# Layer 2 of a graph network: norm and projection in one block, and where its leaky step runs

### Which function is being tuned?

```python
# layer 1: state-space scan over the nodes
dt = softplus(dbc[:, :8] @ w_dt + b_dt)
dA = exp(dt[:, :, None] * A[None])
dBu = dt[:, :, None] * B[:, None, :] * u[:, :, None]
hst = dAt * hst + dBut            # per step; output hst @ Ct

# layer 2: attention with 8 heads of 16 features, n = 2048
h = relu(layernorm(x))
h = (h @ W.T).reshape(n, H, D)
a_src = einsum('nhd,hd->nh', h, attn_src)
a_dst = einsum('nhd,hd->nh', h, attn_dst)
attn = a_src[:, None, :] + a_dst[None, :, :] + adj[:, :, None] * edge_W[:, 0] + edge_b
attn = where((adj > 0)[:, :, None], attn, -inf)
attn = where(attn >= 0, attn, 0.2 * attn)      # the leaky step
attn = softmax(attn, axis=1)
h_out = einsum('ijh,jhd->ihd', attn, h)
```

### Which lines change?

In the scan of layer 1, VectorE forms the first dBu, which GpSimd formed before; its order of sums in the first softplus is another. In layer 2, norm, transposes and projection are one block. The weights W and the attention vectors are multiplied once (W^T att), and 16 columns of the product stand beside W^T, so that one product of 144 columns per block gives V and both logit terms; the rows that go to DRAM come from hT directly. In attention 3 of 7 units have their leaky step on VectorE, where it was 3 of 8.

```diff
--- before.py
+++ after.py
@@ -713,6 +713,10 @@
                     pool.wait_ge(s_du, q + 1)
                     for n in range(DS):
                         g = q * DS + n
+                        if g == 0:
+                            continue
+                        if g == 1:
+                            pool.wait_ge(s_dBu, 1)
                         pool.wait_ge(s_bc[g % BR], 16 * (g // BR + 1))
                         if g >= 2:
                             pool.wait_ge(s_scan, CB * (g - 1))
@@ -956,15 +960,18 @@
                 v.wait_ge(s_one, 1)
                 v.tensor_scalar(sz[:, :, :], sz[:, :, :], -1.0, 1.0, ALU.mult, ALU.add).then_inc(s_one, 1)
                 v.wait_ge(s_one, 2)
+                v.tensor_tensor(sz[:, :, :], e[:, :, :], sz[:, :, :], ALU.add).then_inc(s_sp, 1)
+                v.wait_ge(s_sp, 1)
+                v.wait_ge(s_relu, CB)
+                v.tensor_tensor(dt[:, 0], dt[:, 0], sz[:, :, :], ALU.add).then_inc(s_sp, 1)
+                v.wait_ge(s_sp, 2)
                 v.wait_ge(s_ln, 1)
-                v.tensor_tensor(e[:, :, :], e[:, :, :], sz[:, :, :], ALU.add).then_inc(s_sp, 1)
-                v.wait_ge(s_sp, 1)
-                v.tensor_tensor(l[:, :, :], l[:, :, :], e[:, :, :], ALU.add).then_inc(s_sp, 1)
-                v.wait_ge(s_sp, 2)
-                v.wait_ge(s_relu, CB)
                 v.tensor_tensor(dt[:, 0], dt[:, 0], l[:, :, :], ALU.add).then_inc(s_dt, 1)
                 v.wait_ge(s_dt, 1)
                 v.tensor_tensor(du[:, 0], dt[:, 0], u[:, :, :], ALU.mult).then_inc(s_du, 1)
+                v.wait_ge(s_du, 1)
+                v.wait_ge(s_bc[0], 16)
+                v.tensor_tensor(dBu[:, 0, :, :], du[:, 0], row(bc[:, 0, :], CB), ALU.mult).then_inc(s_dBu, 1)
 
                 def scan(g):
...
@@ -1142,92 +1149,170 @@
 def layer2_project(k, w, V, ad, srcn, nd_rows, of_heads, pick):
 
     with ExitStack() as ctx:
+        FW = D + 2 * H2
...
             @block.sync
             def _(sp):
+                sp.dma_start(WX[:, 0:D], k.io["L2_WT"]).then_inc(s_w, 16)
+                for n in w:
+                    sp.dma_start(w[n][:, :], k.io[n] if len(k.io[n].shape) > 1 else k.io[n].partition_broadcast(P)).then_inc(s_w, 16)
                 sp.dma_start(k.x_kept, k.x[:, :, :]).then_inc(k.s_x_kept, 16)
-                sp.wait_ge(s_asc, 4)
-                sp.dma_start(nd_rows, asr[:, :]).then_inc(s_ass, 16)
+                sp.wait_ge(s_ndc, NC)
+                sp.dma_start(nd_rows, ndS[:, :]).then_inc(s_nds, 16)
+                sp.wait_ge(s_w, 16 * LOADS)
                 sp.wait_ge(k.s_x_kept, 16)
-                sp.wait_ge(s_ass, 16)
-
-            tp = k.ps(pctx, "l2_tp", [P, 4, CH])
-            vp = k.ps(pctx, "l2_vp", [P, 3, CH])
-            ap = k.ps(pctx, "l2_ap", [P, NB, 2 * H2])
+                sp.wait_ge(s_nds, 16)
 
             @block.tensor
+
+                def turn(c):
+                    if c >= 2:
+                        pe.wait_ge(s_hT, c - 1)
+                    for b in range(4 * c, 4 * c + 4):
+                        pe.wait_ge(s_h, b + 1)
+                        pe.transpose(tr[:, c % 2, ds(b % 4 * P, P)], h[:, b, :], k.ident[:, :]).then_inc(s_tr, 1)
+
+                def project(c):
+                    pe.wait_ge(s_hT, c + 1)
+                    pe.wait_ge(s_wx, 2)
+                    if c >= 2:
+                        pe.wait_ge(s_vc, c - 1)
+                        pe.wait_ge(s_ndc, c - 1)
+                    pe.matmul(nd[0:H2, c % 2, :], WN[:, :], hT[:, ds(c * CH, CH)], start=True, stop=True).then_inc(s_ndp, 1)
+                    for b in range(4 * c, 4 * c + 4):
+                        pe.matmul(vp[:, c % 2, b % 4 // 2, ds(b % 2 * FW, FW)], hT[:, ds(b * P, P)], WX[:, :], start=True, stop=True).then_inc(s_v, 1)
+
+                pe.wait_ge(s_w, 16 * LOADS)
+                pe.transpose(nd[:, 0, 0:D], WX[:, 0:D], k.ident[:, :]).then_inc(s_wt, 1)
+                turn(0)
+                pe.wait_ge(s_wc, 1)
                 pe.wait_ge(s_att, 3)
-                for c in range(NC):
-                    pe.wait_ge(s_h2Tc, c + 1)
-                    pe.matmul(tp[0:H2, c, :], att[:, 2 * H2:], h2T[:, ds(c * CH, CH)], start=True, stop=True).then_inc(s_asp, 1)
-                for b in range(NB):
-                    pe.wait_ge(s_h2Tc, b // 4 + 1)
-                    pe.matmul(ap[:, b, :], h2T[:, ds(b * P, P)], att[:, 0:2 * H2], start=True, stop=True).then_inc(s_a, 1)
+                pe.matmul(nd[:, 1, 0:3 * H2], W[:, :], att[:, :], start=True, stop=True).then_inc(s_wa, 1)
+                for c in range(1, NC + 1):
+                    if c < NC:
+                        turn(c)
+                    project(c - 1)
 
             @block.scalar
             def _(act):
-                for c in range(NC):
...
+                act.preload_act_table(ACT.Sqrt)
+
...
+                def keep(c):
+                    act.wait_ge(s_tr, 4 * c + 4)
+                    act.activation(hT[:, ds(c * CH, CH)], tr[:, c % 2, :], ACT.Copy).then_inc(s_hT, 1)
+
+                def keep_nd(c):
+                    act.wait_ge(s_ndp, c + 1)
+                    act.activation(ndS[:, ds(c * CH, CH)], nd[0:H2, c % 2, :], ACT.Copy).then_inc(s_ndc, 1)
+
+                deviation(0)
+                for c in range(NC + 2):
+                    if c + 1 < NC:
+                        deviation(c + 1)
+                    if c < NC:
+                        act.wait_ge(s_sh, c + 1)
+                        for b in range(4 * c, 4 * c + 4):
+                            act.activation(h[:, b, :], k.x[:, b, :], ACT.Relu, bias=k.shift[:, b:b + 1], scale=k.rstd[:, b:b + 1]).then_inc(s_h, 1)
+                    if c == 0:
+                        act.wait_ge(s_wt, 1)
+                        act.activation(W[:, :], nd[:, 0, 0:D], ACT.Copy).then_inc(s_wc, 1)
+                    if 1 <= c <= NC:
+                        keep(c - 1)
+                    if c >= 2:
+                        keep_nd(c - 2)
...
+
+                def scaled(c):
+                    v.wait_ge(s_std, c + 1)
+                    scale_and_shift(v, mv, std, k.rstd, k.shift, c, s_rs, c, s_sh)
+
+                def attention_weights():
+                    v.wait_ge(s_w, 16 * LOADS)
+                    first = w["L2_eW"][:, :]
+                    v.scalar_tensor_tensor(weak[:, :], first, -1.0, first, ALU.mult, ALU.max).then_inc(s_ph, 1)
+                    for n, name in enumerate(("L2_src", "L2_dst")):
+                        v.tensor_scalar(att[:, ds(n * H2, H2)], w["head_mask"][:, :], w[name][:, 0:1], None, ALU.mult).then_inc(s_att, 1)
+                    v.wait_ge(s_ph, 1)
...
+                def turned_weights():
+                    v.wait_ge(s_wa, 1)
+                    v.tensor_copy(WX[:, D:], nd[:, 1, 0:2 * H2]).then_inc(s_wx, 1)
+                    v.tensor_copy(WN[:, :], nd[:, 1, ds(2 * H2, H2)]).then_inc(s_wx, 1)
+
...
+                def keep_V(c):
+                    v.wait_ge(s_v, 4 * c + 4)
+                    both = vp[:, c % 2, :, 0:2 * FW].rearrange("p q (r f) -> p q r f", f=FW)
+                    for q in range(2):
+                        v.tensor_copy(Vv[:, ds(4 * c + 2 * q, 2), :, 0:HD], both[:, q, :, 0:D].rearrange("p r (h d) -> p r h d", d=HD))
+                    v.tensor_copy(srcn[:, chunk_of(c), :].rearrange("p (q r) h -> p q r h", q=2), both[:, :, :, ds(D, H2)])
+                    v.tensor_copy(ad[:, chunk_of(c), :].rearrange("p (q r) h -> p q r h", q=2), both[:, :, :, ds(D + H2, H2)]).then_inc(s_vc, 1)
+
+                moments(v, k.x, st, mv, 0, s_st, 0, s_mv)
+                scaled(0)
+                attention_weights()
+                moments(v, k.x, st, mv, 1, s_st, 1, s_mv)
+                scaled(1)
+                moments(v, k.x, st, mv, 2, s_st, 2, s_mv)
+                scaled(2)
+                turned_weights()
+                moments(v, k.x, st, mv, 3, s_st, 3, s_mv)
+                scaled(3)
                 v.memset(V[:, NB * H2 * VW:], 0.0)
                 v.memset(Vv[:, :, :, HD:VW], 1.0)
-                for c in range(4):
-                    v.wait_ge(s_v, 4 * c + 4)
-                    v.tensor_copy(Vv[:, 4 * c:4 * c + 4, :, 0:HD], vp[:, c % 3, :].rearrange("p (b h d) -> p b h d", h=H2, d=HD)).then_inc(s_vc, 1)
-                v.wait_ge(s_a, NB)
-                v.tensor_copy(srcn[:, :, :], ap[:, :, 0:H2])
-                v.tensor_copy(ad[:, :, :], ap[:, :, H2:])
+                keep_V(0)
+                per_head()
+                for c in range(1, NC):
+                    keep_V(c)
 
 
 def layer2_maxima(k, w, ad, srcn, rows, of_heads, cj, bj):
@@ -1400,7 +1485,7 @@
 
 
     with ExitStack() as ctx:
-        LEAKY_ON_VECTOR = (0, 0, 1, 0, 0, 1, 0, 1)
+        LEAKY_ON_VECTOR = (0, 1, 0, 1, 0, 0, 1)
         PR, XR, ER, BR = 3, 3, 3, 3
         NU = H2 * UNITS
         ND0 = k.sb(ctx, "l2_ND", [P, N])
```

(71 more changed lines are left out.)

### What did one profiled run look like?

How to read it: one execution, slowest core, us unless ns; L and a number is a source line. 1 busy time by engine, 2 the same in 40 slices (tenths; PEclk the granted TensorE clock), 3 DMA queues, 4 the chain that set the end, 5 groups by cost and what they waited for, 6 DMA issues and landing times. The chain is left out here.

```text
span 1877.1 us, 19818 instructions
## 1 busy us (share of the span) xinstructions
PE 1483.1 (79%) x6620; PEld 617.2 (33%) x6700; DVE 1432.4 (76%) x1659; ACT 1227.5 (65%) x1424; POOL 214.8 (11%) x112
## 2 busy tenths in 40 slices
PE   6998878776677786577777787766977669999996
PEld 4674323332232223222222222223532143433333
DVE  5335379999749999799898989877756757788874
ACT  6665666664469996599999999962118824444432
POOL 0000058877200000000000000011001100000000
PEclk9999989999889998799999999996989979999998
DMA  8105422222222220444444444423446325555541
GB/s 313 72 1 203 180 67 73 66 66 73 78 82 85 90 90 23 146 142 169 164 158 155 159 168 160 144 82 113 171 157 212 113 101 169 165 171 168 169 134 45
DMA packets 84668, 239.24 MB, mean 127 GB/s; under 512 B 10627, under 2 KB 16910, under 8 KB 80718
## 3 DMA queue, kind: packets, MB, share of 16 engines
q1 hardware_dynamic: 84566, 237.96, 38.1%
HBM read 201.03 MB, written 36.90 MB: 127 GB/s over the span
## 5 line engine op out<-in xcount | busy, mean ns | idle before, releaser
L1485 PE MATMUL l_acc<-l_E,l_V 128*32 128x512 f32 x1024 | 136.4, 604 | 98.5 <-ACT l_E L1528 71.1
L1519 ACT ACTIVATE l_ps<-l_X,l_ad,l_per_head 128x1024 f32<-128x1024 f32 x160 | 193.6, 1211 | 20.0 <-DVE l_X L1555 4.7
L2390 ACT ACTIVATE l_U<-l_ps,l_e 128x1024 f32<-128x1024 f32 x96 | 106.9, 1114 | 136.8 <-PE l_ps L2290 136.8
L2301 PE MATMUL l_acc<-l_W,l_hW 128*128 128x512 f32 x384 | 186.0, 607 | 12.5 <-DVE l_W L2441 6.1
L1308 ACT ACTIVATE l_t<-l_masked,l_ad 128x1024 bf16<-128x1024 f32 x180 | 181.1, 1259 | 0.0
L979 DVE TENSOR_TENSOR_SCAN l_hs<-l_dA,l_state,l_dBu 128x512 f32<-128x512 f32 x128 | 157.1, 1271 | 16.4 <-POOL l_dBu L719 7.5
L1530 ACT ACTIVATE l_E<-l_ps 128x1024 f32<-128x1024 f32 x160 | 161.3, 1008 | 8.7 <-PE l_ps L1474 8.7
L2441 DVE TENSOR_TENSOR l_W<-l_U,adjT 128x1024 f32<-128x1024 f32 x96 | 117.5, 1224 | 60.9 <-ACT l_U L2390 60.4
L1562 DVE SCALAR_TENSOR_TENSOR l_ps<-adjT,l_per_head,l_X 128x1024 f32<-128x1024 f32 x96 | 124.1, 1292 | 46.9 <-ACT l_E L1528 41.5
L719 POOL TENSOR_TENSOR l_dBu<-adjT,l_bc 128x1024 f32<-128x1024 f32 x64 | 150.5, 2359 | 54.5 <-DVE l_hs L979 39.6
L1474 PE MATMUL l_ps<-l_BT,ident_b 128*128 128x512 bf16 x496 | 150.2, 382 | 0.8
(11 more groups left out here) (370 smaller groups left out, 2652.1 us busy)
## 6 DMA issues: line engine op xcount, KB each, us to landing
l_BT<-adj_masks SPq DMA_DIRECT2D x128, 512.0 KB, 3.3
l_mk<-l_masks SPq DMA_DIRECT2D x96, 512.0 KB, 3.6
adjT<-in_adjT SPq DMA_DIRECT2D x16, 1024.0 KB, 6.7
l_bc<-l_b_rows SPq DMA_DIRECT2D x64, 256.0 KB, 3.1
l_masks<-l_mk SPq DMA_DIRECT2D x32, 512.0 KB, 3.7
adj_bf<-l_adj_b SPq DMA_DIRECT2D x32, 256.0 KB, 2.0
adj_masks<-l_mask SPq DMA_DIRECT2D x16, 512.0 KB, 2.9
l_BT<-l_masks SPq DMA_DIRECT2D x16, 512.0 KB, 3.9
```

The costliest lines, as they stand in the source:

```text
L1485: mm = pe.matmul(acc[ds(c * 32, 32), :], V[:, ds((jb * H2 + h) * VW, 32)], E[:, (2 * G + c // 2) % ER, ds(c % 2 * CH, CH)], start=jb == 0, ...
L1519: act.activation(ps[:, g % PR, :, :].rearrange("p q c -> p (q c)"), X[:, g % XR, :], ACT.Prelu, bias=ad[:, jb, h:h + 1], scale=of_heads["e ...
L2301: mm = pe.matmul(acc[:, q, :], hW[:, jb, :], W[:, g % 2, ds(q * CH, CH)], start=jb == 0, stop=jb == NB - 1, skip_group_check=True)
```

### What were the times without the change?

| what | value |
|---|---|
| median of 3 runs | 1879.42 us |
| the profiled execution's time | 1878.91 us |
| its span | 1877.1 us |
| busy over the span: PE, DVE, ACT, POOL | 1483.1, 1432.4, 1227.5, 214.8 us |
| norm and projection of layer 2, first load (501.94) to the first load of the maxima (531.71) | 29.8 us |
| first scan instruction, start | 249.20 us |
| attention, 775 to 1250 us: PE, DVE, ACT busy | 371.2, 422.4, 448.2 of 475.0 us |
| the same stretch, granted TensorE clock | 1.00 |
| Prelu (L1519), mean of one | 1211 ns |
| Exp of a unit on ScalarE (L1530) / on VectorE (L1528) | 1008 / 1190 ns |
| X of a unit on ScalarE (L1555) / leaky step on VectorE (L1562) | 1220 / 1292 ns |

### What happened to the run time?

New time over old: 0.9971, so close to no change.

The changed kernel takes 1875.94 us (median of 20 runs, 1872.14 to 1880.6), the kernel before 1882.64 us (20 runs): ratio 0.9971, 95% interval 0.9962 to 0.9979, so 5.5 us less (4.0 to 7.2) by the ratio; the two medians lie 6.7 us apart. Forecast were 18 us less.

What follows compares the result with a forecast made beforehand. The prediction took ScalarE to set attention's pace and VectorE to bound the scan. From 1879.4 us it took 13 (attention), 4 (norm and projection) and 2 (scan's start): 1860.4, say 1861 us, range 1853 to 1871.

Steps and rivals of the forecast that it cites:

- 16 us in attention by its steady rate: Layer 2 attention: 1.821 us a unit with the old share, 1.759 with the new, so 16 us less over 256 units.
- I take back 3 us: Attention: VectorE's copy and division once per head and the little play of three PSUM buffers cost 3 us of the gain.
- That ScalarE sets the pace in the steady state: Layer 2 attention: ScalarE, busy 448.2 of 475.0 us, sets the pace; VectorE is busy 422.4 us.
- VectorE would be nearly full without being the bound: Attention: VectorE's busy time grows from 422 to about 439 us in a stage of about 459 us, almost full.
- Norm and projection, 4 us less: Layer 2 norm and projection, 29.8 us: saved barrier, copies and products, against waits of about 5 us; 4 us less.
- The scan's start, 2 us less: Layer 1 scan: first sum during the logarithm, VectorE's 1.22 us product for GpSimd's 2.33; 2 us less, and it stays.
- The way to the other side: Attention: VectorE becomes the bound, stage grows 10 us, the rest gives back 4: 1885 us; chance of slower 0.04.
- the 13 us of the forecast: Attention: net gain of the new share, 16 us by the unit prices with 3 us taken back.

### Why was the prediction wrong?

The forecast was 1861 us, with a range of 1853 to 1871; the kernel took 1875.94 us, 5.5 us under the kernel before and not 18.

The main cause: attention goes through eight heads, and at each of the seven changes of head TensorE must wait for VectorE to copy the finished sums out of the one accumulator (the PSUM tile in which the products of E, the Exps, with V are summed over a head); with three leaky steps in seven on VectorE this copy comes later, behind more of VectorE's work in its one queue. TensorE then waits 20.5 us in all for it where it was 10.6, its clock falls from 2.4 to 1.2 GHz for a few us at six of the seven changes, and ScalarE, which sets the pace, waits 25.3 us for its PSUM where it was 9.9. These 15.4 us eat the 16 us that the new share gives in the steady state. With VectorE's copy moved one unit (128 x 1024 logits) earlier in its program and nothing else altered, the kernel took 1855.2 us, and attention 456.0 us in place of 476.0. With the new share alone put into the kernel before, the same waits came (24.9 us) and the kernel took 1882.7 us, level with the kernel before.

Point by point:

- The step that failed: the forecast gave the new share 16 us in attention by its steady rate, then said "I take back 3 us" for VectorE's copies and divisions and the little play of three PSUM buffers. The term named the right instruction and was mis-sized: in its place stand 15.4 us more of ScalarE's waits for TensorE, and 1.7 us for VectorE's X. It named the copies as work of VectorE, not what stands behind a copy: TensorE's first product of the head, the shift behind that product in TensorE's order (it adds shift and mask to the next unit's PSUM), and the Exp that waits for it. The trace of the kernel before showed this chain already, in 6.7 us of ScalarE's waits at the seven changes of head (0.95 us at each).
- That ScalarE sets the pace in the steady state, at 1.821 us a unit with the old share and 1.759 with the new: right. Measured between like instructions of the steady state, 1.816 and 1.753 us. The forecast that VectorE would be nearly full without being the bound was right too: it was busy 435.1 of 472.0 us, and stayed so (435.1 of 452.0) in the kernel with the early copy.
- That TensorE's clock would stay where it was in attention, at a granted clock of 1.00, was taken for granted. Its mean fell to 0.97 over the stage. With twelve products of zeros ahead of each wait for the copy it stayed up at the changes of head, and attention took 469.7 us in place of 476.0: by that run 6.3 us of the loss are the clock's.
- Norm and projection, 4 us less: 5.6 us. VectorE's wait for the weights did hold up ScalarE (5.04 us), as said, and the first rows of h came 4.1 us later in the stretch (forecast: about 5). The rows for DRAM were stored 4.7 us earlier in it all the same; which of the saved barrier, products and copies gave how much was not measured.
- The scan's start, 2 us less: 2.2 us up to the first scan. Whether all of it stays through the scan is not settled: from first to last scan instruction the profile of the change took 242.7 us and that of before 241.2, while other profiles with the same scan took 239.4 to 242.5. Up to the start of attention the two parts together keep 7.2 of their 7.8 us.
- The way to the other side, VectorE as the bound at about 1.88 us a unit (a figure that the forecast does not work out): it did not come, as the steady rate was 1.753 us. What came is a path that the forecast did not name.

With the old share of 3 in 8 put back, the changed kernel took 1876.3 us, so the measured gain is that of the scan's start and the projection. With the copy moved one unit earlier under both shares, 3 in 7 took 1855.2 and 3 in 8 took 1867.8 us: 12.6 us, close to the 13 us of the forecast. The new share needed the copy moved, and the forecast took the copy's place in the program as harmless.

The Trainium skill says (PSUM — Partial Sum Buffer, "Engine vs sequencer instructions") that the queues of ScalarE, VectorE and GpSimd are strictly first in, first out, and that products complete in program order. The traces agree: in the changed kernel the copy at 946.71 us follows a leaky step (944.32) and an X (945.52) in VectorE's order, though its own data had been ready by the end of the old head's last product (941.65 + 1.07 = 942.7 us), and the shift starts only behind the product that waits for it.

### What carries over to other kernels?

When work moves to an engine that still has room, look past its busy share to the rare instructions in its queue that another engine waits for, here one 0.68 us copy per head; each instruction put ahead of it is paid once per turn by the engine that sets the pace. Place such a copy as early as its data allows, ahead of work with play. Sum a stage as steady rate times units plus the cost of its turns, and read both from the trace before the change: its waits had the turns already, 6.7 us in seven.

### What did the runs show of the hardware that was not expected?

In the changed kernel TensorE was busy 385 of attention's 472 us and its clock stood at 1.00 in the steady state. Single waits of 2.71 to 3.86 us, at six of the seven changes of head, were each followed by products at 1.2 GHz, and the wait of 1.98 us at the seventh was not; the eight products with V behind such a wait took up to 1.94 us in place of 1.07. Filling the wait with twelve products of zeros (2.75 us) kept the clock at 1.00 at the changes of head and made the kernel faster, 1867.1 us against 1875.9.

The length of a wait does not decide it alone. In the kernel before with only the new share, the products behind waits of 2.71 and 3.12 us stayed at the higher clock (two products of a shift in 0.60 us), while those behind 2.80, 2.99, 3.08 and 4.13 us slowed (up to 1.06 us). With the filler, and likewise with the early copy, the clock fell once away from the changes of head (0.91 over 20 us, within 1062 to 1102 us): this came behind a wait of 2.08 us for an Exp, and two products of a shift then took up to 1.06 us. A wait of 2.06 us in the changed kernel with the old share put back (932.4 us) left the clock up. What tells these cases apart was not found.
